# A new order for the shared expert's pieces beside a top-k search

### Which function is being tuned?

```python
h = x.reshape(-1, 256)                                # 2048 tokens
scores = sigmoid(h @ gate_w.T)                        # 16 experts
topk_score, topk_ids = top_k(scores.T, 256)           # 256 tokens for each expert
xin = h[topk_ids]
eo = silu(xin @ gw.T + gb) * (xin @ up_w.T + up_b)    # F = 1024
eo = eo @ down_w.T + down_b
out = zeros_like(h).at[topk_ids].add(eo * topk_score)
shared = silu(x @ sh_gate_w.T) * (x @ sh_up_w.T)      # SH = 512
shared = shared @ sh_down_w.T
return out + shared
```

### Which lines change?

The list of pieces beside the rounds has `down` 0 after `gate_up` 5, `down` 1 after `gate_up` 7 and also `down` 2; the lists behind the search get other pieces, and fewer in all. VectorE's place for taking a piece is counted with an allowance of 6 products instead of 4. The first quarter of `gate_up` 0 is issued ahead of the sum of the first count. The low parts of token groups 1 to 3 (two VectorE subtractions each) stand in rounds 3, 5 and 11 instead of 1, 6 and 13.

```diff
-        PIECES = gates(0, 1, 2, 3, 4) + downs(0) + gates(5) + downs(1) + gates(6, 7, 8, 9, 10)
+        PIECES = gates(0, 1, 2, 3, 4, 5) + downs(0) + gates(6, 7) + downs(1) + gates(8, 9) + downs(2) + gates(10)
         DIGITS = ROUNDS // 2
         BESIDE, MADE = [[] for _ in range(DIGITS)], [[] for _ in range(DIGITS + 2)]
+        FIRST, EARLY = [("gate_up", 0, 0)], 6
         products = sum(3 if kind == "gate_up" else 4 for kind, m in PIECES) * 4
         made = 0
         for piece in quarters(PIECES):
             BESIDE[made * DIGITS // products].append(piece)
             made += 3 if piece[0] == "gate_up" else 4
             if piece[2] == 3:
-                MADE[next(r for r in range(DIGITS + 2) if made * DIGITS <= products * (r - 1) + 4 * DIGITS)].append(piece)
-        PLACES, LISTS, IDS = quarters(gates(11) + downs(2)), quarters(downs(3) + gates(12, 13)), quarters(downs(4))
-        REST, LAST = quarters(gates(14, 15) + downs(5)), quarters(downs(6, 7))
-        LOWS = {1: 1, 6: 2, 13: 3}
+                MADE[next(r for r in range(DIGITS + 2) if made * DIGITS <= products * (r - 1) + EARLY * DIGITS)].append(piece)
+        PLACES, LISTS, IDS = quarters(gates(11) + downs(3)), quarters(gates(12) + downs(4) + gates(13)), quarters(gates(14, 15))
+        REST, LAST = quarters(downs(5, 6)), quarters(downs(7))
+        LOWS = {3: 1, 5: 2, 11: 3}
...
+            make(FIRST)
             for r in range(DIGITS):
                 pe.wait_ge(t_done, r + 1)
                 nc.tensor.matmul(bank[6][:, 256:259], pm[:, 0, :], cnt[:, 0:3], start=True, stop=True).then_inc(off_done, 1)
-                make(BESIDE[r])
+                make([piece for piece in BESIDE[r] if piece not in FIRST])
```

### What did one profiled run look like?

The page is one execution under the profiler, slowest core; times in us unless marked ns, Lnnn a source line. Parts: engine busy times, 40 slices in busy tenths (PEclk is TensorE's granted clock), DMA queues, the critical chain, the costliest instruction groups (busy, mean ns, idle before and its releaser), DMA issues. The chain is left out here.

```text
span 742.8 us, 11058 instructions
## 1 busy us (share of the span) xinstructions
PE 601.8 (81%) x3567; PEld 479.0 (64%) x3567; DVE 613.6 (83%) x2397; ACT 359.7 (48%) x580; POOL 115.5 (16%) x114
## 2 busy tenths in 40 slices
PE   5598887647677105978888999999999999999994
PEld 3364343312222002467776788999999999999994
DVE  7589999999999789698777735888888888888882
ACT  5652663513313108567402005677666666667661
POOL 3000000000000000100000012333333333343321
PEclk9977999978879656999999999999999999999998
DMA  7232425033100044020710016666666666666411
GB/s 279 54 61 57 57 43 72 0 76 43 18 6 0 0 185 191 2 58 0 229 75 15 30 43 244 206 206 207 207 207 208 214 226 225 229 226 227 110 21 21
DMA packets 65992, 85.06 MB, mean 115 GB/s; under 512 B 42670, under 2 KB 55086, under 8 KB 59406
## 3 DMA queue, kind: packets, MB, share of 16 engines
q1 hardware_dynamic: 59790, 75.70, 31.8%
q0 software_dynamic: 6144, 8.65, 6.0%
HBM read 70.63 MB, written 13.71 MB: 114 GB/s over the span
## 5 line engine op out<-in xcount | busy, mean ns | idle before, releaser
L1532 PE MATMUL gps<-xgT,wt 128*128 128x256 f32 x768 | 113.0, 283 | 1.7 <-PEq L1148 1.7
L1532 PE MATMUL ups<-xgT,wt 128*128 128x256 f32 x768 | 113.0, 283 | 0.0
L1532 PEld LDWEIGHTS gps<-xgT,wt 128*128 128x128 f32 x768 | 101.2, 192 | 2.0 <-issue 2.0
L1532 PEld LDWEIGHTS ups<-xgT,wt 128*128 128x128 f32 x768 | 101.3, 192 | 0.0
L1586 ACT ACTIVATE silE<-gps,bT 128x256 f32<-128x256 f32 x128 | 60.8, 475 | 80.1 <-PE gps L1532 79.6
L1539 PE MATMUL ops<-wt,hidE 128*128 128x256 f32 x768 | 98.2, 284 | 0.0
L1539 PEld LDWEIGHTS ops<-wt,hidE 128*128 128x128 f32 x768 | 93.9, 190 | 0.1
L1626 DVE SCALAR_TENSOR_TENSOR hidden_full<-ups,bT,silE 128x256 f32<-128x256 f32 x128 | 61.7, 482 | 30.0 <-PE ups L1532 22.1
L472 DVE TENSOR_TENSOR_SCAN rows<-upper,entry_ring,dist 128x33 f32<-128x33 f32 x286 | 79.9, 279 | 6.4 <-DMA dist<-distances 1.3
L1507 POOL DMA_INDIRECT out_x<-sout,ids x32 | 55.7, 1741 | 177.5 <-DVE sout L1646 172.7
L1139 POOL DMA_INDIRECT xg<-token_rows,ids x32 | 47.4, 1482 | 140.3 <-DVE ids L1358 116.2
(11 more groups left out here) (308 smaller groups left out, 1067.8 us busy)
## 6 DMA issues: line engine op xcount, KB each, us to landing
wn<-w_experts SPq DMA_DIRECT2D x27, 1024.0 KB, 7.4
raw<-w_experts SPq DMA_DIRECT2D x21, 1024.0 KB, 7.9
distances<-root SPq DMA_DIRECT2D x32, 128.0 KB, 2.4
dist<-distances SPq DMA_DIRECT2D x16, 256.0 KB, 4.6
X<-x SPq DMA_DIRECT2D x4, 512.0 KB, 6.8
C<-in_C SPq DMA_DIRECT2D x1, 2048.0 KB, 14.5
token_rows<-wn SPq DMA_DIRECT2D x1, 2048.0 KB, 7.8
out_x<-sout SPq DMA_DIRECT2D x8, 256.0 KB, 2.1
```

What stands on the lines that cost most here:

```text
L1532: last = nc.tensor.matmul(ps[n % turn][:, :], wt[k][:, w, at:at + P], xgT[k][:, x, kc * CAP:(kc + 1) * CAP], start=(kc == 0 and i == 0), s ...
```

### How long did it take before?

| | before |
|---|---|
| median of three runs | 743.29 us (742.76 to 743.29) |
| profiled execution, its own time | 744.56 us |
| its span | 742.8 us |
| busy TensorE / VectorE / ScalarE | 601.8 / 613.6 / 359.7 us |
| TensorE busy, window 370 to 380 us | 7.96 us, granted clock 0.83 of full speed |
| TensorE busy, window 380 to 390 us | 10.00 us, granted clock 1.00 |
| TensorE busy, window 390 to 400 us | 7.30 us, granted clock 1.00 |

### What happened to the run time?

The kernel now needs 1.0% less time.

The changed kernel takes 735.24 us (median of four runs, 734.49 to 737.89) against 743.02 us (742.3 to 743.29): ratio 0.990, 95% interval 0.988 to 0.992. The profiled execution took 737.89 us, its span is 736.1 us.

The account below looks back on a forecast made before the run. It took TensorE to hold the path where the change acts: search 3.9 us less, tail about 3.6 less, experts unchanged, so 743.3 − 7.5 = 735.8 us, range 734.0 to 738.8.

Parts of the forecast that it names:

- the wait ahead of down 0 and those in rounds 11 to 13: Search, old order: TensorE idles 2.04 us ahead of down 0; waits for late unit tiles repeat in rounds 11 to 13.
- the early quarter: Search, round 0: the early quarter shortens it to about what VectorE needs, 0.5 us less.
- A round of twelve products: Search: with the stalls gone, fifteen rounds of twelve products at 2.98 us each cost 44.7 us.
- rounds in which VectorE takes a tile and also makes a low part: Search: about 1 us set against the gain for these rounds; search about 45.2 us, 3.9 less.
- every unit tile is taken two rounds after its gate piece: Search: the new order takes every unit tile two rounds after its gate piece; no separate size given.
- 3.5 us for the products: Behind the search: 140 products left instead of 156, 16 × 0.22 = 3.5 us less.
- the 0.60 us ahead of the id sums: Behind the search: two gate pieces now cover the id arithmetic, so the 0.60 us idle before the id sums goes.
- some 1.8 us later: Behind the search: the ids come some 1.8 us later than 431.50.
- The gather was covered by the 32 down products: Behind the search: the remaining 32 down products take 7 us, which should still cover the gather.
- 7.5 were forecast: Whole kernel: all of the gain reaches the end, the experts unchanged; 743.3 − 7.5 = 735.8 us.
- TensorE as the path: Where the change acts, TensorE holds the path, badly; the fifteen count rounds take 49.06 us.
- The slower case: VectorE paces rounds at 3.4 us; late gather idles TensorE 3 us, slowed clock follows: about 748 us; slower 0.03.

### Why was the prediction right, and where a term was off?

The forecast was 735.8 us with a range of 734.0 to 738.8; 735.24 was measured. The main cause has two halves of nearly equal size. Both lie in the stage, the time from the first count of the search for the scores to the first product of the experts.

**The search lost 4.58 us (49.06 to 44.48), mainly because TensorE no longer waits for unit tiles (the outputs of the `gate_up` pieces, gates for short) that VectorE takes late.** The prediction named the wait ahead of down 0 and those in rounds 11 to 13. TensorE's idle time in the search fell from 5.33 to 0.46 us. With the new order alone, and the work behind the search as it was, the search took 44.67 us. With downs 0 and 1 back at their old places it took 47.65; in two rounds of 4.55 and 4.60 us TensorE waited 1.32 and 1.36 us for tiles taken a round late. In the kernel before, taking tile 3 one round earlier removed 3.00 us by itself: 2.04 us of idle time ahead of down 0 went, and the sixteen down products behind it, which had run in part while the granted clock was at 0.50, took 3.86 us instead of 5.54. About 0.6 of the 4.58 us is the early quarter's: with it put back behind the first count the search took 45.08 us.

**The part behind the search lost 4.31 us (44.00 to 39.69), because sixteen products moved into TensorE time that the search had free, and the new lists hide the id arithmetic and the gather.** With the old order of those lists and the same products it took 41.79 us: counted in this order, 2.21 of the 4.31 us came from the moved work, 2.10 from the lists. The moved work cost the search nothing: 44.67 us with 164 products in the new order, 44.48 with 180.

Where terms were off:

- A round of twelve products was put at 2.98 us, fifteen of them at 44.7. Full rounds measured 3.00, and the search 44.48. The prediction gave 45.2, since it added about 1 us for rounds in which VectorE takes a tile and also makes a low part. That term was too large. Of the three rounds with a low part only one led to a visible wait, 0.47 us ahead of gate 4: behind the low part in round 3 VectorE came to tile 2, whose buffers gate 4 needs, only at 370.32 us, when TensorE's round 4 had begun at 370.30. (The profile names ScalarE's Silu as the releaser, but the program waits there for tile 2.) Elsewhere VectorE had room: it waited for the sum of the counts in seven rounds, 2.4 us in all.
- The early quarter was put at 0.5 us. Put back, it cost 0.65 us of the stage, in one run.
- The prediction said that every unit tile is taken two rounds after its gate piece. The lists take tiles 6 and 7 one round after; no wait came of it.
- Behind the search the prediction counted 3.5 us for the products, said that the 0.60 us ahead of the id sums goes, and then summed to only 3.6. Busy time fell by 3.71 and idle time by 0.60, together 4.31. The ids came 1.66 us later relative to the search's end. The prediction put them some 1.8 us later; counted from the search's end, that was near. The gather was covered by the 32 down products, as forecast.
- So the stage gave 8.89 us where 7.5 were forecast, while the medians differ by 743.02 − 735.24 = 7.78. The profiled execution of the changed kernel reached the stage 2.20 us later than that of before, so those two spans differ by only 742.8 − 736.1 = 6.7 us. The changed kernel's runs reach from 734.49 to 737.89 us; where the other executions lost or gained is not shown. That the forecast lies within 0.6 us of the median is therefore in part luck: the sum was 1.4 us short for the stage, and the spread of the runs hid most of it.
- The prediction took TensorE as the path. That holds for 180 products in the search. With 164 in the new order, VectorE's counts pace part of it: TensorE waited 2.1 us for them, in four places. The slower case that it described, rounds of 3.4 us set by VectorE and a late gather with a slowed clock behind it, did not come.
- The changed allowance for taking tiles, 6 products instead of 4, changes no list in the changed kernel. The order and the rounds of twelve products put the takes in time there. Taken alone in the kernel before, it is worth 3.00 us of the stage.

### What carries over to other kernels?

When two engines run fixed lists in lockstep, compare for each item the round in which it is made, the round in which the other engine takes it and the round in which it is needed; an item needed in a round before that of its take cost a wait of 0.47 to 2.04 us here. One needed in the round of its take cost 0.47 us at one gate and nothing at the others, and moving a consumer back behind one more piece removed the wait at no cost that shows. Then look for engine time left free by a serial chain and fill it from a stage behind it: here the search took 44.67 us with 164 products and 44.48 with 180, so the sixteen products' time came off the end. Judge such a change by the stage it touches, since the whole time of one kernel spread by 3.4 us in four runs and by 7.9 in ten, while the parts of the stage that an edit left alone repeated within 0.1.

### What did the runs show of the hardware?

One wait cost more than its own length. In the kernel before, 2.04 us of idle time ahead of the down products was followed, about 1.4 us after they had begun at 1.00, by about 3 us at a granted clock of 0.50, and sixteen down products took 2.44 + 3.10 us; without the wait, in the kernel with one tile taken a round earlier, they took 1.89 + 1.97 us at 1.00. Waits of 1.32 and 1.36 us in the kernel with the downs at their old places were followed by no such fall: the clock stayed at 1.00 in the windows around them.
